# Experts' stage of a Mamba-MoE layer: the sixth hidden tiles of both branches share one bank, the down adapter runs a step later, the output behind the fourth step's products

### What does this kernel compute?

```python
base_up = xt @ w_up.T
base_gate = xt @ w_gate.T
for e in range(NUM_EXPERTS):
    c = jnp.sum(jnp.where(sf == e, wf, 0.0), axis=1)
    lo_up = LORA_ALPHA * (xt @ up_A[e].T @ up_B[e].T)
    lo_gate = LORA_ALPHA * (xt @ gate_A[e].T @ gate_B[e].T)
    h_e = jax.nn.silu(base_up + lo_up) * (base_gate + lo_gate)
    ch = c[:, None] * h_e
    mixed_h = mixed_h + ch
    lora_down = lora_down + LORA_ALPHA * (ch @ down_A[e].T @ down_B[e].T)
out = mixed_h @ w_down.T + lora_down
```

### Which lines change?

The gate's 64 rows of the sixth tile get the 64 empty columns of the up weights, so that one set of products fills one bank: up in partitions 0 to 63, gate in 64 to 127. The low part of the sixth tile's values is written into partitions 64 to 127 of the high part, against weights that are stored twice, so that the down adapter and the output take two passes there instead of three. The down adapter runs three steps behind instead of two, the steps of z move with it by one, and the output stands behind the products of step 4. Some operations on VectorE and ScalarE change places.

```diff
     def by_tiles(src):
+        return [((al, slice(0, FULL), al), src[0:FULL * P, :].rearrange("(t p) n -> p t n", p=P)),
+                ((slice(0, LAST), FULL, al), src[FULL * P:HID, :]),
+                ((slice(LAST, 2 * LAST), FULL, al), src[FULL * P:HID, :])]
...
+            "wu": [((al, al, slice(0, HID)), d["w_up"]),
+                    ((al, al, slice(HID, HP)), d["w_gate2"][:, :, FULL * P:HID])],
...
+        def gate_of(h):
+            h %= HT
+            return ps_u[h % 2][LAST:2 * LAST, :] if h == FULL else ps_g[h % 2][:]
+        def low_of(hi, lo, h):
+            return (hi, slice(LAST, 2 * LAST)) if h % HT == FULL else (lo, slice(0, P))
+        def down_passes(pe, out, hi, lo, w_h, w_l, h, start, stop, swap):
+            full = slice(0, P)
+            terms = ([(hi, full, w_h), (hi, slice(0, LAST), w_l)] if h == FULL else
+                     [(hi, full, w_h), (lo, full, w_h), (hi, full, w_l)])
+            for m, (x, rows, w) in enumerate(terms):
+                a, b = (x[rows], w[rows]) if swap else (w[rows], x[rows])
+                last = pe.matmul(out, a, b, start=start and m == 0, stop=stop and m == len(terms) - 1)
+            return last
... TensorE, one step
-                if h == 4 and live(n - 1, NBLK):
-                    if live(n, NBLK):
-                        pe.wait_ge(amf_done, 4 * (n + 1))
-                    output(n - 1, 1 - k)
...
+                    if h == 1:
+                        at_least(pe, p1_done, c - 1)
+                    if h == FULL:
+                        at_least(pe, s1_done, c - 1)
+                        for kt in range(KT):
+                            three_passes(pe, ps_u[j][:], wu_h[:, kt, hid], wu_l[:, kt, hid],
+                                         x2h[k][:, kt, :], x2l[k][:, kt, :], kt == 0, False)
+                        pe.wait_ge(aml_done, 4 * n + 2)
+                        for b_h, b_l, a in ((bu_h, bu_l, 0), (bg_h, bg_l, 1)):
+                            last = three_passes(pe, ps_u[j][:], b_h[:, hid], b_l[:, hid],
+                                                am_h[k][:, a, :], am_l[k][:, a, :], False, a == 1)
...
                     last.then_inc(ug0_done, 1)
+                if h == 4 and live(n - 1, NBLK):
+                    if live(n, NBLK):
+                        pe.wait_ge(amf_done, 4 * (n + 1))
+                    output(n - 1, 1 - k)
...
-                if live(c - 2, STEPS):
-                    hh = (h - 2) % HT
+                if live(c - 3, STEPS):
+                    hh = (h - 3) % HT
... ScalarE: z_h at h == 4 instead of 3, mix_h behind both SiLUs instead of before them
... GpSimd: the sum of z at h == 3 instead of 2
... VectorE: z_f at h == 3 instead of 2, z_l at h == 4 instead of 3; in a step:
... before: ch_l, z_f, evacuation of the output, am_l, z_l, mix_l, first gate product, second gate product
... after: ch_l, z_f, am_l, z_l, first gate product, evacuation of the output, second gate product, mix_l
```

More of the change, by code:

```diff
@@ L38 @@
 HP = HT * P
+FULL = HID // P
+LAST = HID - FULL * P
 EPS = 1e-5
@@ L1172, in _ @@
             v.tensor_scalar(soft[:], soft[:], inv[:, 0:1], None, ALU.mult).then_inc(soft_done, 1)
-EXPERT_WEIGHTS = (("au", [KT, P]), ("ag", [KT, P]), ("wu", [KT, HP]), ("wg", [KT, HP]), ("bu", [HP]), ("bg", [HP]),
+EXPERT_WEIGHTS = (("au", [KT, P]), ("ag", [KT, P]), ("wu", [KT, HP]), ("wg", [KT, FULL * P]), ("bu", [HP]), ("bg", [HP]),
                   ("da", [HT, P]), ("wd", [HT, DM]), ("db", [DM]))
@@ L1193, in by_tiles @@
     def by_tiles(src):
-        full = HID // P
-        return [((al, slice(0, full), al), src[0:full * P, :].rearrange("(t p) n -> p t n", p=P)),
-                ((slice(0, HID - full * P), full, al), src[full * P:HID, :])]
+        return [((al, slice(0, FULL), al), src[0:FULL * P, :].rearrange("(t p) n -> p t n", p=P)),
+                ((slice(0, LAST), FULL, al), src[FULL * P:HID, :]),
+                ((slice(LAST, 2 * LAST), FULL, al), src[FULL * P:HID, :])]
     loads = {"au": [((al, al, al), d["up_a"])],
              "ag": [((al, al, al), d["gate_a"])],
-             "wu": [((al, al, slice(0, HID)), d["w_up"])],
-             "wg": [((al, al, slice(0, HID)), d["w_gate2"])],
+            "wu": [((al, al, slice(0, HID)), d["w_up"]),
+                    ((al, al, slice(HID, HP)), d["w_gate2"][:, :, FULL * P:HID])],
+             "wg": [((al, al, al), d["w_gate2"][:, :, 0:FULL * P])],
              "bu": [((al, slice(0, HID)), d["up_b"])],
-             "bg": [((al, slice(0, HID)), d["gate_b"])],
+             "bg": [((al, slice(0, FULL * P)), d["gate_b"][:, 0:FULL * P]),
+                    ((al, slice(HID, HP)), d["gate_b"][:, FULL * P:HID])],
              "da": by_tiles(d["down_a"]),
@@ L1264, in mix_slot, with valid @@
             return (HT * k + h) % 4
+        def valid(h):
+            return slice(0, LAST if h % HT == FULL else P)
+        def gate_of(h):
[11 more added lines that the diff above has]
+            return last
         def walk(eng, step):
@@ L1351, in output @@
                         for h in range(HT):
-                            three_passes(pe, out, mix_h[:, h, tok], mix_l[:, h, tok],
-                                         wd_h[:, h, :], wd_l[:, h, :], h == 0, False)
+                            down_passes(pe, out, mix_h[:, h, tok], mix_l[:, h, tok],
+                                        wd_h[:, h, :], wd_l[:, h, :], h, h == 0, False, True)
                         last = three_passes(pe, out, z_h[:, tok], z_l[:, tok], db_h[:], db_l[:], False, True)
@@ L1368, in step @@
                     j = h % 2
-                    for out, w_h, w_l, b_h, b_l, a, read in (
+                    if h == 1:
[9 more added lines that the diff above has]
+                                                am_h[k][:, a, :], am_l[k][:, a, :], False, a == 1)
+                    for out, w_h, w_l, b_h, b_l, a, read in () if h == FULL else (
                             (ps_u[j], wu_h, wu_l, bu_h, bu_l, 0, s1_done),
@@ L1387, in step @@
                     pe.wait_ge(aml_done, 4 * (nn + 1))
-                    for out, b_h, b_l, a in ((ps_u[hh % 2], bu_h, bu_l, 2), (ps_g[hh % 2], bg_h, bg_l, 3)):
+                    gate = ps_u[hh % 2] if hh == FULL else ps_g[hh % 2]
+                    for out, b_h, b_l, a in ((ps_u[hh % 2], bu_h, bu_l, 2), (gate, bg_h, bg_l, 3)):
                         last = three_passes(pe, out[:], b_h[:, prev], b_l[:, prev],
-                                            am_h[kk][:, a, :], am_l[kk][:, a, :], False, True, True)
+                                            am_h[kk][:, a, :], am_l[kk][:, a, :], False, out is not gate or a == 3,
+                                            True)
                     last.then_inc(ug1_done, 1)
-                if live(c - 2, STEPS):
-                    hh = (h - 2) % HT
-                    nn = n if h >= 2 else n - 1
+                if live(c - 3, STEPS):
+                    hh = (h - 3) % HT
+                    nn = n if h >= 3 else n - 1
                     if hh == 0:
@@ L1398, in step @@
                     for r in range(2):
-                        pe.wait_ge(chl_done, 2 * (c - 2) + r + 1)
-                        last = three_passes(pe, ps_d[r][:], da_h[:, hh, :], da_l[:, hh, :],
-                                            ch_h[r][hh % 2][:], ch_l[r][hh % 2][:], hh == 0, hh == HT - 1)
+                        pe.wait_ge(chl_done, 2 * (c - 3) + r + 1)
+                        last = down_passes(pe, ps_d[r][:], ch_h[r][hh % 2][:], ch_l[r][hh % 2][:],
+                                           da_h[:, hh, :], da_l[:, hh, :], hh, hh == 0, hh == HT - 1, False)
                     last.then_inc(da_done, 1)
@@ L1423, in step @@
                         at_least(act, da_done, c - 3)
-                        act.activation(ch_h[r][j][:], ch_f[r][j][:], ACT.Copy).then_inc(chh_done, 1)
-                if h == 3 and live(n - 1, NBLK):
+                        on = valid(h - 2)
+                        act.activation(ch_h[r][j][on], ch_f[r][j][on], ACT.Copy).then_inc(chh_done, 1)
+                if h == 4 and live(n - 1, NBLK):
                     act.wait_ge(zf_done, n)
@@ L1432, in step @@
                     split_am(n, k, (2, 3))
+                if live(c, STEPS):
+                    act.wait_ge(ug0_done, c + 1)
+                    at_least(act, chl_done, 2 * (c - 1))
+                    at_least(act, mixf_done, c - 1)
+                    on = valid(h)
+                    act.activation(ch_f[0][j][on], ps_u[j][on], ACT.Silu).then_inc(s0_done, 1)
+                if live(c - 1, STEPS):
+                    act.wait_ge(ug1_done, c)
+                    on = valid(h - 1)
+                    act.activation(ch_f[1][1 - j][on], ps_u[1 - j][on], ACT.Silu).then_inc(s1_done, 1)
                 if live(c - 4, STEPS):
@@ L1438, in step @@
                     at_least(act, fin_done, 2 * nn)
[L1439 to L1448, removed]
+                    on = valid(hh)
```

(36 more changed lines are left out.)

### What did one profiled run look like?

How to read it: one execution, slowest core, us unless ns; L and a number is a source line. 1 busy time by engine, 2 the same in 40 slices (tenths; PEclk the granted TensorE clock), 3 DMA queues, 4 the chain that set the end, 5 groups by cost and what they waited for, 6 DMA issues and landing times. The chain is left out here.

```text
span 2094.5 us, 33996 instructions
## 1 busy us (share of the span) xinstructions
PE 1936.9 (92%) x11814; PEld 1719.2 (82%) x11814; DVE 1504.5 (72%) x2468; ACT 1080.5 (52%) x1881; POOL 1213.4 (58%) x1730
## 2 busy tenths in 40 slices
PE   3774999999999999999999999999886799999997
PEld 3763998998999999989999999898784688888886
DVE  6994777777777778778778778777457456666663
ACT  3664556556556566556556556555434233333332
POOL 2553666666666666666666666664434455555553
PEclk9886999999999999999999999999997899999998
DMA  3336433423434424334334434430746321112200
GB/s 103 129 122 170 94 64 86 104 63 77 100 65 79 99 63 82 97 63 83 94 66 84 93 67 84 72 68 16 194 138 231 107 61 61 51 56 60 55 21 21
DMA packets 137989, 180.25 MB, mean 86 GB/s; under 512 B 43216, under 2 KB 83312, under 8 KB 137840
## 3 DMA queue, kind: packets, MB, share of 16 engines
q1 hardware_dynamic: 137840, 178.34, 34.4%
HBM read 135.54 MB, written 42.76 MB: 85 GB/s over the span
## 5 line engine op out<-in xcount | busy, mean ns | idle before, releaser
L602 POOL TENSOR_SCALAR mix_dec<-mix_cum,c_cumT 128x256 f32<-128x256 f32 (+1 forms) x1024 | 416.2, 426 | 415.7 <-DVE mix_ps_c L744 407.1
L736 DVE TENSOR_TENSOR mix_bc<-mix_ps_p,mix_bc 128x512 fp32r<-128x512 f32 x512 | 346.9, 687 | 198.5 <-ACT mix_bc L699 123.9
L706 ACT ACTIVATE mix_m_h<-mix_ps_c 128x384 fp32r<-128x384 f32 x512 | 248.8, 492 | 417.6 <-DVE mix_ps_c L744 403.0
L71 PE MATMUL mix_ps_p<-m_xh,mix_w_h 128*128 128x512 f32 x1024 | 413.2, 403 | 13.8 <-DVE mix_w_l L713 10.5
L72 PE MATMUL mix_ps_p<-m_xl,mix_w_h 128*128 128x512 f32 x1024 | 400.8, 391 | 0.0
L73 PE MATMUL mix_ps_p<-m_xh,mix_w_l 128*128 128x512 f32 x1024 | 400.3, 391 | 0.0
L608 POOL TENSOR_TENSOR mix_dec<-mix_dec,mix_mask 128x512 f32<-128x512 f32 x256 | 330.4, 1291 | 21.3
L744 DVE TENSOR_TENSOR mix_ps_c<-mix_ps_c,mix_dec 128x384 f32<-128x384 f32 x512 | 286.5, 565 | 53.5 <-PE mix_ps_c L73 35.5
L72 PE MATMUL mix_ps_c<-mix_bc 128*128 128x256 f32 (+1 forms) x1024 | 286.1, 279 | 0.0
L71 PE MATMUL mix_ps_c<-mix_bc 128*128 128x256 f32 (+1 forms) x1024 | 283.9, 277 | 0.6 <-DVE mix_m_l L753 0.6
L73 PE MATMUL mix_ps_c<-mix_bc 128*128 128x256 f32 (+1 forms) x1024 | 283.6, 277 | 0.0
(11 more groups left out here) (239 smaller groups left out, 3933.3 us busy)
## 6 DMA issues: line engine op xcount, KB each, us to landing
mix_cum<-cum_scratch SPq DMA_DIRECT2D x64, 1024.0 KB, 9.1
vT_scratch<-e_vs SPq DMA_DIRECT2D x16, 512.0 KB, 3.2
val_scratch<-e_vtok SPq DMA_DIRECT2D x16, 512.0 KB, 2.7
mix_w_raw<-w_bc SPq DMA_DIRECT2D x32, 256.0 KB, 4.5
mix_vst<-val_scratch SPq DMA_DIRECT2D x128, 64.0 KB, 6.9
mix_vT<-vT_scratch SPq DMA_DIRECT2D x64, 128.0 KB, 2.8
y_scratch<-mix_yst SPq DMA_DIRECT2D x64, 128.0 KB, 2.5
out_yb<-y_scratch SPq DMA_DIRECT2D x64, 128.0 KB, 3.0
```

The source lines that it names most:

```text
L71: pe.matmul(out, wh, xh, start=start, stop=False, skip_group_check=skip)
L602: last = pool.tensor_scalar(dec[t % 3][:, s, c * SEQ:c * SEQ + w], cum[i % 3][:, j, s * SEQ + c * P:(s + 1) * SEQ], ncumT[:, tile, g * GH ...
L706: act.activation(m_h[(t - 1) % 2][:, s, :], ps_c[:, s, 0:LW], ACT.Copy).then_inc(mh_done, 1)
L736: v.tensor_tensor(bc[t % 2][:, 1, b, :], ps_p[(2 * t + b) % PB][:], f32(bc[t % 2][:, 0, b, :]), ALU.subtract).then_inc(bl_done, 1)
```

### What were the times without the change?

| what | before |
|---|---|
| median of 3 runs | 2098.65 us (2098.51 to 2100.74) |
| profiled execution, its own time | 2096.27 us |
| its span in the profile | 2094.5 us |
| PE busy, whole span | 1936.9 us (92%) |
| window 1841 to 1888 us, experts' stage: PE / DVE / ACT / POOL busy of 47 us | 46.14 / 28.79 / 16.74 / 25.63 us |
| window 2029 to 2076 us, last block: PE busy of 47 us, granted clock | 40.03 us, 0.92 |

### What did the forecast say?

TensorE was taken to set the pace in the experts' stage. Products -18.4, small waits -3.5, output's wait for z +8.4 and step 1 +4.8 gave -8.7 us, so 2090 us, 2079 to 2098 in 8 cases of 10.

### What happened to the run time?

Slower: a run takes 0.57% more time than it did.

| what | before | after |
|---|---|---|
| median, runs side by side | 2098.51 us (5 runs) | 2108.23 us (2105.45 to 2110.86, 5 runs) |
| ratio, 95% interval | | 1.0057 (1.0043 to 1.0070) |
| profiled execution, its own time | 2096.27 us | 2110.85 us |
| PE products in the span | 11814 | 11718 |
| one steady block, from output to output | 55.3 us | 56.7 us |

The account below looks back on a forecast made before the run.

Parts of the forecast that it names:

- the saving in products: Experts' stage, TensorE: eight 512-column and four 256-column products fewer, 2.3 us a block, 18.4 us over eight blocks.
- The wait of the output for z: Before the output: z ends about 6.8 us later, the output moves 4.1 us; 1.2 us new wait in seven blocks, 8.4 us.
- The wait of step 1: Start of step 1: TensorE waits for VectorE's second product of the packed bank, some 0.6 us per block, 4.8 us in all.
- the 0.6 us that VectorE's new order was to bring: Before step 1: VectorE's new order brings its second product of the packed bank forward by about 0.6 us.
- The small waits before the adapter and the output: Waits before the down adapter and the output should go, an estimated 0.5 us in each of seven blocks, 3.5 us.
- the loading of weights: Loading of weights: gets a few more transfers, for which the prediction counted nothing.
- The strongest way to the other side: Every block: output waits 2.5 us for z, step 1 waits 1.8 us; 20 + 14 against 22 us, about 2110 us.

### Why was the prediction wrong?

The forecast was 2090 us, 8.7 us faster; the kernel took 2108.2 us, 9.7 us slower, a ratio of 1.0057 (1.0043 to 1.0070).

**The main cause: the saving in products, counted as 18.4 us, came to nothing, because the change puts products of 64 rows among products of 128, and each change between the two costs TensorE about 0.2 us.** The step that failed is "8 x 0.227 + 4 x 0.121 = 2.3 us a block": it counted the products that go and took those that stay at their old price. Six products of the sixth tile's up and gate do go, 1.36 us a block. But in the down adapter and the output the pass that stays was cut to 64 rows. It brings twelve changes of the row count a block, four in the adapter (1.94 us where 1.13 was due) and eight in the output (0.74 us where 0.36 was due, four times): 2.33 us a block, 18.6 us in eight. In these two places the saving of 0.93 us became a loss of 1.4.

- Shown by taking it away: with all 128 rows in that pass, the same number of products and the same order, the changed kernel took 2096.4 us instead of 2108.2, level with the kernel before (0.9998, 0.9988 to 1.0008). Of the 2.3 us a block 1.4 came back; TensorE, faster in the adapter, then lost 0.5 us before the next block's adapter and 0.2 us before the output in longer waits for VectorE's work on z, the result of the down adapter.
- Shown by putting it in alone: the kernel before, with only that pass of the sixth tile cut to 64 rows, took 2109.8 us, a ratio of 1.0059 (1.0038 to 1.0079).
- It goes with the change of the row count and not with the short product: with as many 64-row products set side by side in pairs, six changes a block instead of twelve, two neighbours paid in the trace for two changes as one had done, 0.38 us in the output. The kernel took 2102.6 us, 1.0035 (1.0020 to 1.0049), a block 55.9 us instead of 56.6.
- In the records a load of weights runs some 0.1 us ahead of its product in the output, but at a change it starts with the product. The Trainium skill says of this, in "TensorEngine Tiling (Array Packing)", section "Tiling Modes", under "Key Properties", that changing the tiling mode drains TensorE, and counts 64 rows as another mode than 128; the trace agrees in so far as each change costs about 0.2 us, and no record shows whether a drain is the reason. The same skill's "TensorE: Matmul & The Clock Gate", in "Step-by-step: what each phase is for", says that the row count does not matter to the time of a load; that holds for the load itself, 0.18 us for 64 rows and 0.19 for 128, and not for the distance between products.

Being level again after one edit does not by itself single this cause out: the two waits below, taken away one at a time, gave back 11.1 and 10.4 us. But for those two the forecast had counted 13.2 us, and for the changes of the row count nothing.

**The wait of the output for z: nearly the right size, for a reason that the rows do not bear out.** The forecast had z end a step later and the output move back by less, and put 1.2 us of wait on each of seven blocks, 8.4 us; the records show 1.28 us in six and 2.35 us in one, 10.0 us. It had come down from a full 2.0 us because z would no longer hold up GpSimd. But from z's first operation on VectorE to the start of its last one it took 7.7 us before and 7.8 after; what got shorter is the last subtraction itself, 0.68 us instead of 1.78. In the one block where that took 1.75 us the wait was 2.35 us. The size was luck in that part. With the adapter and z in their former steps the changed kernel took 2097.1 us (0.9996, 0.9985 to 1.0008), and that wait was gone.

**The wait of step 1 (a block's second hidden tile) for the second gate product of the tile before: right in kind, too small.** 0.6 us a block were forecast beyond the 0.29 us that were there before; 1.17 to 1.27 us came, 0.9 us beyond it, 8.4 us in seven blocks instead of 2.0 before. The rows behind the forecast gave 1.07 us less 0.6, which is 0.47 and not 0.6. And the 0.6 us that VectorE's new order was to bring did not come: before, the second SiLU ran from 1851.58 to 1852.16 and the product ended 1.12 us behind it, at 1853.28; after, it is 1.09 us (1800.03 to 1801.12). With the gate's products first in that step the kernel took 2097.8 us (1.0000, 0.9986 to 1.0013).

**The small waits before the adapter and the output, forecast to go: right, and worth more than counted.** They went, some 3.4 us by the brackets (2.5 for the mixed tiles, 0.9 for z) against 3.5 counted; from start to start they had cost about twice as much, 0.96 us a block.

**The sum from start to start**, in five steady blocks, set against the forecast: products -2.3 us a block and changes of the row count +2.3, where -2.3 was forecast; the output's wait +1.5 (forecast 1.2); step 1 +0.9 (1.5 less the 0.6 of before; forecast 0.6); the small waits -1.0 (forecast -0.5). That gives +1.4 us; a block went from 55.2 to 56.6 us. The forecast comes to -1.0. So 2.3 of the 2.4 us between the two are the changes of the row count; the errors in the waits nearly cancel.

**Nothing large is left over.** With all three mended the kernel took 2074.9 us, a ratio of 0.9890 (0.9874 to 0.9907), and a block 52.3 us instead of 55.3: the 2.3 us of products and some 0.7 us of small waits. The packing, the loading of weights and the place of the output therefore cost nothing that can be seen beside that.

The strongest way to the other side that the forecast named, 2110 us by waits two to three times as long (2.5 us for z, although its own sum calls 2.0 the full wait, and 1.8 us in step 1), hit the time almost, with the wrong mechanism: the larger part of the miss was not a wait at all.

### What carries over to other kernels?

Count a product that is cut to fewer rows by its neighbours: where zeros or a harmless further term can fill the array, keep the row count the same in the whole stream, and where short products must be, set them side by side. When an engine's instructions follow one another without a gap, read the distance from start to start: the bracket of idle time shows nothing of this loss, and busy time little of it. When a chain of small operations moves by a whole step and its consumer by less, write down both shifts before counting on the slack.

### What did the runs show that was not expected?

- A change between 64 and 128 rows costs TensorE about 0.2 us, at 256 and at 512 columns alike (0.38 us for two changes in the output, 0.81 us for four in the adapter), in steady blocks at a granted clock of 1.00. About half of it falls on the step behind the change.
- A stop of TensorE costs more than its recorded idle time: the wait of 1.28 us before the output delayed the next start by 1.44 us, and taking that wait or the one of step 1 away (1.2 us) made a block 1.5 us shorter.
- VectorE's subtraction for the low part of a tile, 128 x 512, took 1.53 us in the mean of the steady blocks after the change and 1.03 us before, and 0.68 us for the shortest ones before. The long ones run beside operations of GpSimd, but those of 0.68 us do so too for about three quarters of their time in the records; the cause was not tried and stays open.
